# Graph attention kernel: biases in the node table as bf16 parts, one-hots of a round's first two batches written between the additions before it

## The diff under test

- The biases: `b_out` moves from the end (GpSimd added it to all of `x`) into the table. GpSimd splits the sum of the mixed `b_lin`, `b_out` and `b_gate` into three bf16 parts, one in each of three partitions, and the bias product of each batch is a bf16 product over three partitions instead of an fp32 product over one.
- The loads of `x` come in 10 parts instead of 4; the weights have semaphores of their own, and TensorE's first steps wait for fewer of them.
- `sums` starts as a row of 1e-16 and 1e-16 times `b_out`, copied by GpSimd to all 98 blocks, instead of zeros, and the addition of 1e-16 to the denominators is gone.
- In the rounds, VectorE writes the one-hots of the first two batches of the next round between the additions of the last two batches of the round in front of it; `find_places` moves into the round, behind batch 5.

```diff
-X_PARTS = 4
+X_PARTS = 10
+BIAS_PARTS = 3
+PLACES_AT = 5
+TINY = 1e-16
...
         @block.gpsimd
             pool.memset(node_rows[:, :, 0:1], 1.0).then_inc(ones_ready, 1)
+            pool.memset(ones_bf, 1.0)
+            pool.wait_ge(consts_ready, 1)
+            pool.wait_ge(bias_loaded, 32)
+            pool.wait_ge(bias_copied, 1)
+            pool.tensor_tensor(bias_row[:, 0:FEAT], bias_row[:, 0:FEAT], bias_left[:, 0:FEAT], ALU.add).then_inc(bias_step, 1)
+            steps = 1
+            for k in range(BIAS_PARTS):
+                pool.wait_ge(bias_step, steps)
+                pool.tensor_copy(bias_cut, bias_row[:, :]).then_inc(bias_step, 1)
+                pool.wait_ge(bias_step, steps + 1)
+                pool.tensor_copy(bias_part[:, :], bias_cut).then_inc(bias_step, 1)
+                pool.wait_ge(bias_step, steps + 2)
+                pool.tensor_tensor(bias_row[:, :], bias_row[:, :], bias_part[:, :], ALU.subtract).then_inc(bias_step, 1)
+                pool.tensor_tensor(bias_part[:, :], bias_part[:, :], ident[0:BIAS_PARTS, k:k + 1].to_broadcast([BIAS_PARTS, WIDTH]), ALU.mult).then_inc(bias_step, 1)
+                pool.wait_ge(bias_step, steps + 4)
+                if k == 0:
+                    pool.tensor_copy(bias_sum[:, :], bias_part[:, :]).then_inc(bias_step, 1)
+                else:
+                    pool.tensor_tensor(bias_sum[:, :], bias_sum[:, :], bias_part[:, :], ALU.add).then_inc(bias_step, 1)
+                steps += 5
+            pool.wait_ge(bias_step, steps)
+            pool.tensor_copy(row_bias, bias_sum[:, :].unsqueeze(1).to_broadcast([BIAS_PARTS, TURN, WIDTH]))
+            pool.drain().then_inc(row_bias_ready, 1)
             pool.wait_ge(table_stored, 16)
-            pool.memset(sums, 0.0).then_inc(sums_blank, 1)
+            pool.wait_ge(blank_row_ready, 2)
+            pool.tensor_copy(sums.rearrange("p (b w) -> p b w", w=WIDTH),
+                             blank_row[:, :].unsqueeze(1).to_broadcast([P, BLOCKS, WIDTH])).then_inc(sums_blank, 1)
...
-            pool.wait_ge(weights_loaded, 16 * 6)
-            for g in range(GROUPS):
-                pool.wait_ge(x_in[set_of[g]], 16 * (set_of.count(set_of[g]) + (set_of[g] == 2)))
-                pool.tensor_tensor(x_at[g], x_at[g], out_bias[:, :].unsqueeze(1).to_broadcast([P, GB, FEAT]), ALU.add).then_inc(x_biased, 1)
...
         @block.tensor
-            pe.wait_ge(weights_loaded, 16 * 6)
+            pe.wait_ge(mixers_loaded, 16 * 2)
...
-                pe.matmul(bank[2 + b % 2][0:NODE_ROWS, 0:n * WIDTH], lhsT=ones[0:1, 0:NODE_ROWS],
+                pe.matmul(bank[2 + b % 2][0:NODE_ROWS, 0:n * WIDTH], lhsT=ones_bf,
                           rhs=row_bias[:, 0:n, :].rearrange("p n f -> p (n f)"), start=True, stop=False)
...
             turn_nodes(0)
             for b in range(len(BATCHES)):
                 if b + 1 < len(BATCHES):
                     turn_nodes(b + 1)
+                if b == 0:
+                    pe.wait_ge(row_bias_ready, 1)
+                    pe.wait_ge(wc_copied, 1)
                 mix_nodes(b)
...
         @block.vector
+            def spread_batch(n, b, at, adds=None):
+                if b % 2 == 0:
+                    dve.nop(nofuse=True)
+                    at.update({(n, t): value for t, value in slot_values(n, b).items()})
+                if adds:
+                    dve.wait_ge(tiles_summed, batches_upto(adds[0]) + adds[1] + 1)
+                for u in range(BATCH):
+                    ins = spread_slot(n, b * BATCH + u, (b % 2) * BATCH + u)
+                    if u == BATCH - 1:
+                        ins.then_inc(spread_done, 1)
+                    if adds:
+                        t = adds[1] * BATCH + u
+                        add_slot(adds[0], t, (adds[1] % 2) * BATCH + u, at[adds[0], t])
...
             place_slots(0)
             find_places(0)
+            at = {}
+            for b in range(2):
+                spread_batch(0, b, at)
             for n in range(ROUNDS):
+                end = batches_of(n)
                 if n + 1 < CHUNKS:
                     prepare(n + 1)
                 if n + 1 < ROUNDS:
                     find_ended(n + 1)
-                at = {}
-                add_slots(n, at, True)
                 if n < CHUNKS:
                     softmax(n)
...
-                add_slots(n, at, False)
-                if n + 1 < ROUNDS:
-                    find_places(n + 1)
+                for b in range(2, end):
+                    spread_batch(n, b, at, (n, b - 2))
+                    if b == PLACES_AT and n + 1 < ROUNDS:
+                        find_places(n + 1)
+                for b in range(2):
+                    if n + 1 < ROUNDS:
+                        spread_batch(n + 1, b, at, (n, end - 2 + b))
+                    else:
+                        add_batch(n, end - 2 + b, at)
             dve.drain()
             dens = sums.rearrange("p (b w) -> p b w", w=WIDTH)[:, :, 0]
-            dve.tensor_scalar(inv_den[:, :], dens, 1e-16, None, ALU.add)
-            dve.drain()
-            dve.reciprocal(inv_den[:, :], inv_den[:, :])
+            dve.reciprocal(inv_den[:, :], dens)
```

More of the change, by code:

```diff
@@ L145, in graph_attention @@
         nodes_t = [early_sb(TURN * NODE_ROWS) for k in range(2)]
-        bg = sb("bg", [1, 1])
         iota_i, iota_row = early_sb(P).bitcast(I32), sb("iota_row", [P, P])
@@ L158, in graph_attention @@
         wcg = early_sb(FEAT + 1)
-        out_bias = sb("out_bias", [P, P])
-        row_bias = early_sb(TURN * WIDTH, 1).rearrange("p (n f) -> p n f", f=WIDTH)
+        bias_row = early_sb(WIDTH, BIAS_PARTS)
+        bias_left = early_sb(WIDTH, BIAS_PARTS)
+        bias_part = early_sb(WIDTH, BIAS_PARTS)
+        bias_cut = early_sb(WIDTH, BIAS_PARTS).bitcast(BF16)[:, 0:WIDTH]
+        bias_sum = early_sb(WIDTH, BIAS_PARTS)
+        row_bias = early_sb(TURN * WIDTH, BIAS_PARTS).bitcast(BF16)[:, 0:TURN * WIDTH].rearrange("p (n f) -> p n f", f=WIDTH)
+        ones_bf = early_sb(NODE_ROWS, BIAS_PARTS).bitcast(BF16)[:, 0:NODE_ROWS]
+        blank_row = early_sb(WIDTH)
         zero_key = sb("zero_key", [1, 1], I32)
@@ L229, in graph_attention @@
         src_loaded, dst_loaded, x_loaded, weights_loaded = sem("src_loaded"), sem("dst_loaded"), [sem(f"x_loaded{q}") for q in range(X_PARTS)], sem("weights_loaded")
+        mixers_loaded, bias_loaded, blank_loaded, blank_row_ready = sem("mixers_loaded"), sem("bias_loaded"), sem("blank_loaded"), sem("blank_row_ready")
+        bias_mixed, bias_copied, bias_step, row_bias_ready = sem("bias_mixed"), sem("bias_copied"), sem("bias_step"), sem("row_bias_ready")
         iotas_ready, consts_ready = sem("iotas_ready"), sem("consts_ready")
@@ L247, in graph_attention @@
         spread_done, tiles_summed, sums_added = sem("spread_done"), sem("tiles_summed"), sem("sums_added")
-        x_in, x_biased = [sem(f"x_in{k}") for k in range(3)], sem("x_biased")
+        x_in = [sem(f"x_in{k}") for k in range(3)]
         dens_ready, pooled_ready, resid_ready = sem("dens_ready"), sem("pooled_ready"), sem("resid_ready")
@@ L358, in _ @@
             pool.memset(node_rows[:, :, 0:1], 1.0).then_inc(ones_ready, 1)
+            pool.memset(ones_bf, 1.0)
[21 more added lines that the diff above has]
+            pool.drain().then_inc(row_bias_ready, 1)
             pool.wait_ge(table_stored, 16)
-            pool.memset(sums, 0.0).then_inc(sums_blank, 1)
+            pool.wait_ge(blank_row_ready, 2)
+            pool.tensor_copy(sums.rearrange("p (b w) -> p b w", w=WIDTH),
+                             blank_row[:, :].unsqueeze(1).to_broadcast([P, BLOCKS, WIDTH])).then_inc(sums_blank, 1)
+            pool.wait_ge(sums_blank, 1)
             for c in range(CHUNKS):
@@ L384, in _ @@
                 pool.wait_ge(pooled_ready, g + 1)
-                pool.wait_ge(x_biased, g + 1)
+                pool.wait_ge(x_in[set_of[g]], 16 * (set_of.count(set_of[g]) + (set_of[g] == 2)))
                 pool.tensor_tensor(mixed[g % Z], mixed[g % Z], x_at[g], ALU.add).then_inc(resid_ready, 1)
@@ L389, in _ @@
         def _(act):
-            act.dma_start(wl_sb[:, :], w_lin).then_inc(weights_loaded, 16)
-            act.dma_start(wo_sb[:, :], w_out).then_inc(weights_loaded, 16)
+            act.dma_start(wo_sb[:, :], w_out).then_inc(mixers_loaded, 16)
+            act.dma_start(wl_sb[:, :], w_lin).then_inc(mixers_loaded, 16)
             act.dma_start(bl_col[:, :], b_lin.rearrange("(n a) -> n a", a=1)).then_inc(weights_loaded, 16)
             act.dma_start(wcg[:, FEAT:], w_gate.rearrange("a n -> n a")).then_inc(weights_loaded, 16)
-            act.dma_start(bg[:, :], b_gate.rearrange("(a n) -> a n", a=1)).then_inc(weights_loaded, 16)
-            act.dma_start(out_bias[:, :], b_out.rearrange("(a n) -> a n", a=1).partition_broadcast(P)).then_inc(weights_loaded, 16)
+            act.dma_start(bias_row[:, 0:FEAT], b_out.rearrange("(a n) -> a n", a=1).partition_broadcast(BIAS_PARTS)).then_inc(bias_loaded, 16)
```

(26 more changed lines are left out.)

## What the kernel has to compute

```python
def ref(x, edge_index, batch, W_lin, b_lin, W_gate, b_gate, W_out, b_out):
    n = x.shape[0]
    row, col = (edge_index[0], edge_index[1])
    messages = x[col]
    gate = messages @ W_gate.T + b_gate
    h = messages @ W_lin.T + b_lin
    g = gate[:, 0]
    seg_max = jax.ops.segment_max(g, row, num_segments=n)
    e = jnp.exp(g - seg_max[row])
    denom = jax.ops.segment_sum(e, row, num_segments=n) + 1e-16
    attn = (e / denom[row])[:, None]
    pooled = jax.ops.segment_sum(attn * h, row, num_segments=n)
    return pooled @ W_out.T + b_out
edge_index = jnp.stack([src, dst])
x = _layernorm(x + ref(x, edge_index, ...), axis=-1)
```

## Baseline

| | |
|---|---|
| time, median of 3 runs | 2744.38 us (2743.91 to 2744.92) |
| the profiled execution's own time | 2740.47 us |
| its span | 2738.1 us |
| busy: TensorE, VectorE, ScalarE, GpSimd | 1200.5, 1643.1, 636.2, 1670.1 us |
| GpSimd's indirect gathers (L368) | 1661, 1576.6 us busy, 949 ns each |
| TensorE's slot products (L602) | 3520 records, 703.0 us |
| VectorE's one-hots (L895), additions (L900) | 1760 each, 516.6 and 612.5 us |

### Profiler output for the unedited kernel

How to read it: one execution, slowest core, us unless ns; L and a number is a source line. 1 busy time by engine, 2 the same in 40 slices (tenths; PEclk the granted TensorE clock), 3 DMA queues, 4 the chain that set the end, 5 groups by cost and what they waited for, 6 DMA issues and landing times.

```text
span 2738.1 us, 27117 instructions
## 1 busy us (share of the span) xinstructions
PE 1200.5 (44%) x5481; PEld 1019.7 (37%) x5481; DVE 1643.1 (60%) x5936; ACT 636.2 (23%) x2103; POOL 1670.1 (61%) x1711
## 2 busy tenths in 40 slices
PE   7942221234534435445344354354453443543460
PEld 4631111234434434434344344343343443443450
DVE  9379998354645645546556456455465564564786
ACT  2221110112213113122132131131221321312206
POOL 0000001777777777777777777777777777777417
PEclk9965555565656656556656566566566565665575
DMA  3020000322222222222222222222222222222113
GB/s 122 1 95 0 0 0 23 82 55 55 55 55 55 56 54 55 56 54 55 56 55 55 55 55 55 55 55 55 55 55 56 55 54 56 55 55 54 48 33 94
DMA packets 87763, 143.50 MB, mean 52 GB/s; under 512 B 28813, under 2 KB 60149, under 8 KB 86981
## 3 DMA queue, kind: packets, MB, share of 16 engines
q0 software_dynamic: 53152, 110.66, 18.0%
q1 hardware_dynamic: 33732, 30.91, 3.4%
q10 hardware_dynamic: 722, 0.20, 0.0%
HBM read 127.83 MB, written 13.83 MB: 52 GB/s over the span
## 4 chain that ended last, share of the span: by engine, by line
POOL 58%; issue 22%; DVE 12%; PE 6%; DMA 1%; ACT 1%; DVEq 0%; SPq 0%; ACTq 0%; POOLq 0%
POOL ring L368 57%; PE bank L512 2%; PE bank L509 2%; DVE rows_b L742 1%; DVE rows_a L741 1%; DVE rows_a L742 1%; DVE rows_b L741 1%; DVE turn_b L742 1%; DVE turn_b L741 1%; DVE turn_a L742 1%; DVE turn_a L741 1%; PE bank L532 1%; PE bank L500 1%; DMA nodes_sb<-in_x 1%; DVE nodes_sb L900 1%
## 5 line engine op out<-in xcount | busy, mean ns | idle before, releaser
L368 POOL DMA_INDIRECT ring<-node_table,gather_at x1661 | 1576.6, 949 | 762.5 <-issue 505.9
L602 PE MATMUL bank<-ring,spread 128*128 x3520 | 703.0, 371 | 307.8 <-DVE nodes_sb L900 272.8
L602 PEld LDWEIGHTS bank<-ring,spread 128*128 128x128 f32 x3520 | 627.7, 272 | 378.6 <-issue 378.2
L895 DVE TENSOR_SCALAR spread<-iota_row,places 128x128 f32<-128x128 f32 x1760 | 516.6, 311 | 334.1 <-PE bank L602 314.8
L900 DVE SCALAR_TENSOR_TENSOR nodes_sb<-nodes_sb,drops,bank 128x129 f32 x1760 | 612.5, 348 | 78.8 <-PE bank L602 31.9
L451 ACT ACTIVATE ring<-ring,weights 128x129 f32<-128x129 f32 x1664 | 491.6, 392 | 0.0
L865 DVE TENSOR_TENSOR_SCAN run_max<-pen,bank 40x128 f32<-40x128 f32 x42 | 17.3, 412 | 477.2 <-PE bank L554 477.2
L554 PE MATMUL bank<-ident,ring 128*40 128x128 f32 x42 | 16.1, 382 | 460.2 <-DMA ring<-node_table,gather_at 460.2
L434 ACT ACTIVATE gather_at<-bank 128x40 int32<-128x40 f32 x42 | 8.6, 204 | 768.4 <-PE bank L542 749.7
L446 ACT ACTIVATE weights<-bank 128x40 f32<-128x40 f32 x42 | 8.6, 204 | 760.4 <-PE bank L566 760.4
L554 PEld LDWEIGHTS bank<-ident,ring 128*40 128x40 f32 x42 | 5.0, 118 | 465.1 <-issue 465.0
(11 more groups left out here) (144 smaller groups left out, 1397.0 us busy)
## 6 DMA issues: line engine op xcount, KB each, us to landing
ring<-node_table,gather_at POOLq DMA_INDIRECT x1661
node_table<-ring SPq DMA_DIRECT2D x1, 6347.7 KB
nodes_sb<-in_x SPq DMA_DIRECT2D x4, 1562.5 KB
ring<-in_x SPq DMA_DIRECT2D x9, 448.0 KB, 6.1
out<-ring SPq DMA_DIRECT2D x9, 448.0 KB
k<-sorted_keys SPq DMA_DIRECT2D x126, 20.0 KB
rows_a<-in_x SPq DMA_DIRECT2D x2, 448.0 KB, 4.9
rows_b<-in_x SPq DMA_DIRECT2D x2, 448.0 KB, 7.2
```

The source lines that it names most:

```text
L368: pool.indirect_dma_start(out=chunk_rows[c % RING][:, t, :], out_offset=None, in_=table[:, :], in_offset=bass.IndirectOffsetOnAxis(ap=gath ...
L602: last = pe.matmul(tile_ps(slot), lhsT=spread[:, slot, :], rhs=ring[:, bass.ds(got[slot], WIDTH)], start=True, stop=True)
L895: return dve.tensor_scalar(spread[:, slot, :], iota_row[:, :], places[n % 2][:, t:t + 1], None, ALU.is_equal)
```

## Measured

The edit saved 2.6% of the run time.

The changed kernel takes 2671.16 us (median of 8 runs, 2669.56 to 2674.3) against 2744.3 us: a ratio of 0.9736, 95% interval 0.9725 to 0.9746, so 73 us less. The profiled executions have spans of 2669.1 and 2738.1 us, 69.0 us apart; the profiled execution of the kernel before took 2740.47 us, 4 us less than its median.

| stretch | before, us | after, us | gained |
|---|---|---|---|
| start to VectorE's first step on turned keys | 151.94 | 95.09 | 56.9 |
| from there to the first gather (the sort) | 314.6 | 326.5 | -11.9 |
| first gather to the start of the last | 2081.6 | 2081.2 | 0.4 |
| from there to GpSimd's first product of the sums | 124.2 | 100.3 | 23.9 |
| from there to the end | 65.8 | 66.0 | -0.2 |

What follows compares the result with a forecast made beforehand. It priced three stretches: the table bound by TensorE, the gathers by their own issue, the remaining rounds carried by VectorE. 43 + 2 + 18 + 2 + 4 - 3 = 66 us off 2744 gave 2678 us, range 2660 to 2696.

Steps and rivals of the forecast that it cites:

- The term for the table: Node table on TensorE: bf16 bias product at 0.3 us saves about 1.27 us in each of 34 batches, 43 us.
- The cap: Table savings come straight off the end, only up to VectorE's 59.71 us idle time after its first sorting phases.
- Earlier weights and loads: Start: earlier weights and smaller x loads, against some seventeen small GpSimd steps before the first bias product, gain 2 us.
- GpSimd's copy over the sums: Sort: GpSimd copies a row where it wrote zeros in 10.6 us; may hold VectorE up, charged 3 us.
- The end: After the gathers: removing GpSimd's additions gives 18 us and 2 us; one-hots made ahead give 3 and 1 us.
- GpSimd's additions to x after the last gather: After the gathers: they stretch one VectorE one-hot to 19.00 us from 0.28; removing them gives 18 us.
- their second part: Second batch of GpSimd's additions to x, over the start of a late round: removing it gives another 2 us.
- the order of the one-hots: Round boundaries: one-hots made ahead save 3 us of TensorE's 4.20 us wait before the last round, 1 us elsewhere.
- The gathers: Gathers from 466.5 to 2549 us wait only for their own issue; one-hots change nothing, the stretch only starts earlier.
- the early part: Before the gathers: 43 us from the table and 2 us from weights and loads, less 3 us for the copy.

## Afterwards

### Why the prediction was right in the time, and where its terms were not

**The main cause.** Of the 69 us between the two profiled spans, 57 come from the node table. There the bias product in fp32 over one row kept TensorE at half its pace for the whole stage: a batch of three node columns took 3.79 us, and with a bf16 bias product 1.48 us. This was isolated from both sides. The kernel before with the bias product alone in bf16 took 2685.37 us (ratio 0.9785). The changed kernel with the product in fp32 over three rows took 2729.9 us instead of 2671.16. With the product in fp32 over 128 rows, most of them zeros, it took 2674.05 us, so it is not the type alone: the fp32 product over one or three rows held the pace down, and neither bf16 over as many rows nor fp32 over 128 rows did. Whether the length of that product counts (1.58 us of a batch of 3.79) was not tested.

**The term for the table, forecast 43 us.** It was argued as 34 batches times 1.27 us, because a bf16 product takes an estimated 0.3 us instead of 1.58. The 0.3 us was right (0.31 us from its start to the next group's). The step that failed was that the rest of the batch would keep its price: the transposes fell from 0.83 to 0.48 us, and the real products from 1.65 to 0.92. The table took 50.9 us instead of 125.4 and so freed 75 us and not 43. Only the 57 us up to the end of VectorE's first sorting phase could be cashed in; for the other 18.22 us TensorE waited for VectorE. The cap was named in the prediction, as VectorE's idle time of 59.71 us, and not thought to be reached.

**Earlier weights and loads, forecast 2 us gained.** Nothing was gained. The first bias product started at 23.36 us, against 23.50 before, since the seventeen small GpSimd steps that prepare the bias parts took until 23.2 us, though the first transposes ran from 14.15 us. They also slowed VectorE: its steps of 128 x 512 in those 11 us took 0.77 to 0.90 us instead of 0.69, and its first phase ended at 95.0 us instead of 92.2. Since that phase now binds, this is a loss of 2.8 us. In the kernel before with a bf16 bias product alone, which has no such steps, VectorE went on to the turned keys at 92.9 us, against 95.1.

**GpSimd's copy over the sums, charged 3 us.** The direction was right and the size was not: the copy of a row over all sums, in place of zeros, held one VectorE `tensor_tensor` for 11.22 us instead of 0.69. With a fill in its place the sort took 10.6 us less and the kernel 2662.77 us instead of 2671.16. The zeros that the kernel before wrote for 10.64 us held up nothing.

This agrees with the Trainium skill, SBUF — State Buffer, section "Who interferes with whom": there the ports that the two engines share are "an exclusive lock", and a VectorE operation with both inputs in SBUF contends with a GpSimd instruction that reads SBUF, not with one that only writes it. The copy reads SBUF and the fill does not, and the rows differ just so, 11.22 against 0.69 us.

**The end, forecast 18 us for GpSimd's additions to x after the last gather, 2 for their second part and 4 for the order of the one-hots, 24 in all.** 23.9 us were measured from the last gather to the first product of the sums. The parts agree as well as they can be told apart: a VectorE one-hot that the additions held for 19.00 us is gone, and it alone was 18.7 us over the usual 0.28. The old order put back cost 4.0 us in that stretch and 5 to 6 us of the time. The two parts do not simply add: with the additions put back under the new order the kernel took 29 us more, since their second part then met one-hots between VectorE's additions of round 41.

**The gathers.** That they wait for nothing but their own issue, and so gain nothing, was read rightly: 2081.6 and 2081.2 us.

So 2678 us was close to 2671 by luck in the early part, where two errors nearly cancelled: it was forecast to give 42 us after the charge for the copy and gave 56.9 - 11.9 = 45. The other 4 of the 7 us are those by which the profiled execution of the kernel before lay under its median.

### What to carry to other kernels

Where one stage of matrix products has a wide fp32 product over one or a few rows (here 387 columns), look at the time per column of the full products beside it: if it is twice that of another stage, the thin product may be slowing its neighbours, and the whole stage is the gain. Before a saving is multiplied out, look for the engine that binds next and cap the gain there. When GpSimd reads SBUF for microseconds, find out which VectorE operation it will meet; a fill in place of a copy held up nothing here.

### What the runs showed of the hardware

TensorE ran the table at two paces, a factor of 1.7 to 2 apart in the same instructions, and the granted clock said 1.00 for both. These are the rows of the windows view (stretch, length, busy us and records by engine, granted clock, DMA share, GB/s): the kernel before, then after.

```profile
60.00:90.00 30.00, 30.00 (x88) 18.72 (x88) 29.93 (x56) 7.82 (x16) 0.00 (x0) 1.00 0.00 1
0.00:18.00 18.00, 0.00 (x0) 0.00 (x0) 14.27 (x60) 1.28 (x1) 0.80 (x7) 1.00 0.48 177
```

```profile
40.00:60.00 20.00, 20.00 (x136) 15.40 (x135) 20.00 (x39) 12.04 (x28) 0.00 (x0) 1.00 0.28 117
77.00:92.00 15.00, 0.00 (x0) 0.00 (x0) 14.93 (x28) 0.00 (x0) 0.00 (x0) 0.50 0.33 139
```

By the granted clock both tables ran at 2.4 GHz, and the figure is 1.00 even for the first 18 us, in which TensorE did nothing. After the table it fell to 0.50 in both kernels, in pauses of TensorE. The same transposes of 128 x 128 behind the table of the kernel before can be held against that:

```profile
149.30 3.25 PE L532 MATMUL bank<-ident,rows_a 128*128 128x128 f32 x14 [0.37 <-ACT ring L417]
153.29 1.81 PE L532 MATMUL bank<-ident,turn_b 128*128 128x128 f32 x14 [0.74 <-DVE turn_b L742]
176.73 3.54 PE L532 MATMUL bank<-ident,turn_a 128*128 128x128 f32 x14 [1.12 <-DVE turn_a L742]
```

The third row ran at a granted clock of 0.50, 1.2 GHz; the first two both stand under 1.00. So the pace rose within some 5 us behind the last fp32 bias product, whose row starts at 147.42 us, with no change of the figure, and just behind the table it was near that of 1.2 GHz. A factor near 2 fits the two levels, 1.2 and 2.4 GHz, so I take the early figure of 1.00 for one that does not yet tell the level. That reading is argued, not shown: no run here records the clock in another way. What is shown are the durations: TensorE was busy without a pause for the whole table in the kernel before and stayed at the slow pace (0.83 us for three transposes), and with a bf16 bias product it went over to the fast one in the second or third batch, near 27 us in the changed kernel and near 31 us with the type alone changed.

The Trainium skill, TensorE: Matmul & The Clock Gate, section "What's actually happening", says that "the default state is throttled, and activity releases the throttle", which depends on how busy the engine has been. By that alone the table before, busy without a pause, should have sped up too. The measurement decides here: the same fp32 product was slow with 3 rows (3.79 us a batch) and fast with 128 rows of mostly zeros (1.64 us).
